# Cross attention interleaved with the next batch's front

## What was changed

The front of batch b+1 is cut into pieces, and the pieces stand in slots of the cross attention of batch b, on every engine. Tables say which piece stands in which slot (TensorE has two slots a pair, after each half of the scores). The front and the context's scores now have two banks each. A pair's scores are made in two halves of 375 columns, and a half of both units is masked by one instruction. Shift and exponent of a pair stand one slot behind its scores, transposes and copies two, weighing three; the ring has four rows. The last weighings, the scaling and the `w_o` projection of batch b are moved among the self attention of batch b+1, and five of the six groups of values among its units, where four were. The last two key groups stand behind the self-attention output projection. The front of the first batch and the cross attention of the last stand alone. The norms' square root goes from ScalarE to GpSimd (a power), and the store's issue from ScalarE to SyncE.

```diff
-V_SELF, V_FROM = 4, 5
+OUT_FROM, V_FROM, V_SELF = 3, 11, 5
+NRING = 4
+FRONT_PE = {0: [("turn_in", 0), ("turn_in", 1)],
+            **{2 + 2 * j + i: [("qkv", j, i)] for j in range(3 * NT) for i in range(2)},
+            **{14 + 2 * g + i: [("keys", g, i)] for g in range(4) for i in range(2)},
+            **{22 + g: [("turn_qk", g)] for g in range(3 * NT)},
+            **{28 + 2 * g + i: [("keys", 4 + g, i)] for g in range(2) for i in range(2)}}
+FRONT_DVE = {0: [("act_in", 0), ("act_in", 1)], 2: [("rotate", 0)], 3: [("rotate", 1)],
+             4: [("add_squares", 0)], 5: [("rotate", 2), ("add_squares", 1)], 6: [("rotate", 3), ("add_squares", 2)],
+             7: [("add_squares", 3), ("close_sums", 0)], 8: [("factors", 0)],
+             9: [("scale_qk", 0), ("scale_qk", 1)], 10: [("scale_qk", 2), ("scale_qk", 3)],
+             12: [("keys_turned", 0)], 13: [("keys_turned", 1)]}
+FRONT_ACT = {4: [("values", 0)], 7: [("values", 1)], 8: [("keys_out", 0)], 9: [("keys_out", 1)],
+             10: [("keys_out", 2)], 11: [("keys_out", 3), ("turned", 0)], 12: [("turned", 2)],
+             13: [("turned", 3)], 14: [("turned", 5)], 15: [("keys_out", 4)], 16: [("keys_out", 5)]}
...
+            def cross_scores(b, p, part):
+                if part == 1 or p >= 1:
+                    pe.wait_ge(cs_masked.sem, cs_masked.at(b, 2 * p + part))
+                for i in range(2):
+                    t, h = cross_unit(2 * p + i)
+                    rows = head_rows_of(h)
+                    mm = nc.tensor.matmul(bank[i][0:TT, 0:HC], q_t[rows, h // 4, t * TT:(t + 1) * TT],
+                                          k_t[rows, h // 4, part * HC:(part + 1) * HC], start=True, stop=True)
+                mm.then_inc(cs_done.sem, 1)
...
+            def middle(b, prev):
...
                 for g in range(N_HYP * NT):
+                    hyp_scores(b, g)
+                    if prev is not None and g == 1:
+                        cross_weigh(prev, NP - 2)
+                    if prev is not None and g in (1, 3):
+                        cross_turn(prev, NU - 2 + g // 2)
+                if prev is not None:
+                    cross_weigh(prev, NP - 1)
+                    turn_sums()
+                    spread_sums(prev, 1)
                 for u in range(NU + 4):
                     if u < N_SDOT:
+                        self_scores(b, u)
                     if 3 <= u < NU + 3:
+                        if u == 3 and prev is not None:
+                            pe.wait_ge(act_ready.sem, act_ready.at(prev, 3 * NT))
+                        self_turn(b, u - 3)
+                    if prev is not None and OUT_FROM <= u < OUT_FROM + NT * KC:
+                        cross_out_step(prev, u - OUT_FROM)
+                    if V_FROM <= u < V_FROM + V_SELF * KC:
+                        values_step(b, u - V_FROM, prev)
                     if u >= 4:
+                        self_weigh(b, u - 4)
...
+            def cross(b, following):
...
+                for p in range(NP + 1):
+                    if p >= 3:
+                        cross_weigh(b, p - 3)
                     if p >= 2:
+                        cross_turn(b, 2 * p - 4)
+                        cross_turn(b, 2 * p - 3)
+                    for part in range(2):
+                        if p < NP:
+                            cross_scores(b, p, part)
+                        if following is not None:
+                            front(following, 2 * p + part)
...
+            for k in range(2 * NP):
+                front(0, k)
+            middle(0, None)
+            with pe.Fori(0, B - 1) as b:
+                cross(b, b + 1)
+                middle(b + 1, b)
+            cross(B - 1, None)
...
         @block.vector
...
+            def cross(b, following):
+                if following is not None:
+                    dve.wait_ge(x_loaded.sem, x_loaded.at(following, 16))
+                    norm(following, x_in, 0)
+                queries_out(b)
+                for p in range(NP + 1):
+                    if p >= 1:
+                        shifted(b, 2 * p - 2)
+                        shifted(b, 2 * p - 1)
+                    if p < NP:
+                        masked(b, p, 0)
+                        masked(b, p, 1)
+                    if following is not None:
+                        front(following, p)
...
         @block.scalar
...
+                for p in range(NP + 2):
+                    if p >= 2:
+                        cross_turned(b, 2 * p - 4)
+                        cross_turned(b, 2 * p - 3)
+                    if 1 <= p <= NP:
+                        cross_exp(b, 2 * p - 2)
+                        cross_exp(b, 2 * p - 1)
+                    if following is not None:
+                        front(following, p)
```

More of the change, by code:

```diff
@@ L256, in weight, with next_inputs @@
                 sp.dma_start(dst[:], src.rearrange("(c p) n -> p c n", p=P)).then_inc(loaded, 16)
[L258 to L264, removed]
+            def next_inputs(b):
                 sp.wait_ge(xb_ready.sem, xb_ready.at(b, 1))
@@ new lines, in _ @@
+            weight(w_k, a["wk"], w_k_in)
+            sp.dma_start(ctx_t[:], batch_of(ctx_v, 0)).then_inc(ctx_loaded.sem, 16)
+            for dst, src in ((w_v, "wv"), (w_proj, "w_proj_t"), (w_q, "wq"), (w_o, "wo")):
+                weight(dst, a[src], weights_in)
+            next_inputs(0)
+            with sp.Fori(0, B - 2) as b:
+                store(b)
+                next_inputs(b + 1)
+            store(B - 2)
+            store(B - 1)
+            sp.wait_ge(x2_stored.sem, 16 * (B + 1))
@@ L273, in _, with turn_in @@
         @block.tensor
         def _(pe):
-            def k_group(b, g, n):
-                c, part = g // 2, g % 2
-                for kc in range(KC):
-                    mm = nc.tensor.matmul(bank[n % 4][:, 0:HC], w_k[:, kc, c * P:(c + 1) * P],
+            def turn_in(b, t):
+                pe.wait_ge(xn_ready.sem, xn_ready.at(b, t + 1))
+                for c in range(KC):
+                    mm = nc.tensor.transpose(bank[2 + t][:, c * TT:(c + 1) * TT], x_n[:, t, c * P:(c + 1) * P],
+                                             ident[0:TT, 0:TT])
+                mm.then_inc(in_tr.sem, 1)
@@ new lines, in qkv @@
+            def qkv(b, j, i):
+                t, part = j // 3, j % 3
+                if i == 0:
+                    pe.wait_ge(in_ready.sem, in_ready.at(b, min(j, 1) + 1))
+                    if j in (2, 3):
+                        pe.wait_ge(rot_parts.sem, rot_parts.at(b, j - 1))
+                    elif j == 4:
+                        pe.wait_ge(vs_ready.sem, vs_ready.at(b, 1))
+                    elif j == 5:
+                        pe.wait_ge(rot_parts.sem, rot_parts.at(b, 3))
+                for kc in (2 * i, 2 * i + 1):
+                    mm = nc.tensor.matmul(bank[2 + j % 2][0:TT, :], act_t[:, kc, t * TT:(t + 1) * TT],
+                                          w_qkv[:, kc, part * D:(part + 1) * D],
+                                          start=(kc == 0), stop=(kc == KC - 1))
+                if i == 1:
+                    mm.then_inc(qkv_done.sem, 1)
@@ L280, in k_group @@
                                           ctx_t[:, kc, part * HC:(part + 1) * HC],
                                           start=(kc == 0), stop=(kc == KC - 1))
[L282 to L289, removed]
+                if i == 1:
+                    mm.then_inc(k_done.sem, 1)
@@ new lines, in turn_qk @@
+            def turn_qk(b, g):
+                t, r = g // 3, g % 3
+                pe.wait_ge(qk_scaled.sem, qk_scaled.at(b, 2 * t + min(r, 1) + 1))
+                if g < 2:
+                    pe.wait_ge(k_ready.sem, k_ready.at(b, g + 3))
+                elif g == 3:
+                    pe.wait_ge(k_turned.sem, k_turned.at(b, 1))
+                else:
+                    pe.wait_ge(q_turned.sem, q_turned.at(b, {2: 1, 4: 2, 5: 3}[g]))
+                for c in range(KC if r < 2 else 2):
+                    src = qk[:, 2 * t + r, c * P:(c + 1) * P] if r < 2 else qk[:, 2 * t + c, D:D + P]
+                    mm = nc.tensor.transpose(bank[2 + g % 2][:, c * TT:(c + 1) * TT], src, ident[0:TT, 0:TT])
+                mm.then_inc(qk_tr.sem, 1)
@@ new lines, in front, with hyp_scores @@
+            def front(b, k):
+                for stage, *part in FRONT_PE.get(k, ()):
+                    if stage == "turn_in":
+                        turn_in(b, *part)
+                    elif stage == "qkv":
+                        qkv(b, *part)
+                    elif stage == "keys":
+                        keys_group(b, *part)
+                    else:
+                        turn_qk(b, *part)
+            def hyp_scores(b, g):
+                t, hh = g // N_HYP, g % N_HYP
+                nk = (t + 1) * TT
+                if g >= N_HYP:
+                    pe.wait_ge(arg_ready.sem, arg_ready.at(b, g - N_HYP + 1))
+                for c in (KC - 1, KC):
```

(224 more changed lines are left out.)

429 lines of the change are left out of this document (180 added, 249 removed).

## What the kernel has to compute

```python
x = x + attn(layernorm(x))        # qkv, rotary; 6 dot heads, 4 hyperbolic heads, 6 cosine heads; causal
x = x + xattn(layernorm(x), ctx)
x = x + experts(layernorm(x))     # untouched by the change

def xattn(x, y):                  # per batch: x 224 x 512, y 750 x 512, 16 heads of 32
    q, k, v = x @ Wq + bq, y @ Wk + bk, y @ Wv + bv
    att = scale * einsum('bthd,bThd->bhtT', q, k)
    att = softmax(att * mask - 1e10 * (1 - mask))
    return einsum('bhtT,bThd->bthd', att, v) @ Wo + bo
```

## Where the time went without the edit

| | us |
|---|---|
| median of the runs | 3416.88 |
| the profiled execution | 3412.75 |
| its span in the trace | 3411.0 |
| TensorE busy in the span | 2833.8 (83%) |
| VectorE busy | 1986.0 (58%) |
| ScalarE busy | 1200.5 (35%) |
| GpSimd busy | 1117.9 (33%) |
| one steady batch of attention, from one `w_o` projection (251.84) to the next (487.41) | 235.57 |

### Profiler output for the unedited kernel

One profiled execution on the slowest core, in us unless ns is written; L12 is line 12 of the kernel. 1 busy time (PEld: TensorE's weight loads), 2 busy tenths in 40 slices (PEclk: granted clock), 3 DMA queues, 4 the chain that ended last, 5 costly groups with the idle time before them and its releaser, 6 DMA issues. The chain is left out here.

```text
span 3411.0 us, 41292 instructions
## 1 busy us (share of the span) xinstructions
PE 2833.8 (83%) x12584; PEld 1564.2 (46%) x12584; DVE 1986.0 (58%) x5674; ACT 1200.5 (35%) x3125; POOL 1117.9 (33%) x1100
## 2 busy tenths in 40 slices
PE   7899899898888998998988559878787878787667
PEld 4464564554654645645556334333333334333222
DVE  3563654545635635645556446767675757576654
ACT  2353344334533632533344213323332333232222
POOL 2102001011011020010110116566666666667665
PEclk8999999999999999999999679999899989998888
DMA  4000000000000000000000129898989899989998
GB/s 145 19 2 12 19 13 1 19 12 1 19 12 19 1 12 19 11 2 19 7 1 1 49 84 364 288 354 329 366 330 372 330 371 335 370 325 365 334 386 324
DMA packets 156974, 515.00 MB, mean 151 GB/s; under 512 B 16848, under 2 KB 27088, under 8 KB 156720
## 3 DMA queue, kind: packets, MB, share of 16 engines
q0 software_dynamic: 129024, 469.82, 36.6%
q1 hardware_dynamic: 24192, 36.95, 3.2%
q10 hardware_dynamic: 3504, 5.19, 0.5%
HBM read 504.56 MB, written 7.34 MB: 150 GB/s over the span
## 5 line engine op out<-in xcount | busy, mean ns | idle before, releaser
L1228 PE MATMUL e_ps_out<-e_rows,e_diag 128*128 128x512 f32 x1792 | 886.7, 645 | 280.0 <-issue 188.3
L1185 POOL DMA_INDIRECT e_rows<-in_experts,e_idx x896 | 907.1, 1012 | 448.4 <-issue 266.0
L1228 PEld LDWEIGHTS e_ps_out<-e_rows,e_diag 128*128 128x128 f32 x1792 | 361.3, 207 | 756.4 <-issue 658.3
L1346 DVE CUSTOM_DVE_ANT_0 e_rows<-e_rows,xn_all 128x512 f32<-128x512 f32 x896 | 568.7, 688 | 172.2 <-DMA e_rows<-in_experts,e_idx 138.8
L1408 ACT ACTIVATE e_diag<-ident_f,e_weight 128x128 f32<-128x128 f32 x896 | 286.3, 390 | 548.5 <-DVE e_weight L1357 212.4
L832 POOL TENSOR_TENSOR rstd<-var_eps,minus_half 112x2 f32<-112x2 f32 x16 | 11.5, 718 | 1169.3 <-DVE var_eps L518 1169.3
L689 DVE SCALAR_TENSOR_TENSOR ring<-ps_s,mask 112x750 f32<-112x750 f32 x256 | 239.8, 937 | 120.7 <-PE ps_s L447 120.7
L459 PE MATMUL ps_t<-ident,ring 112*125 112x112 f32 x1536 | 244.5, 298 | 32.9 <-ACT prob_t L796 32.9
L796 ACT COPY prob_t<-ps_t 125x336 f32<-125x336 f32 x512 | 200.1, 444 | 197.8 <-PE ps_t L459 197.8
L699 DVE CUSTOM_DVE_ANT_0 ring<-ring,mask_bias 112x750 f32<-112x750 f32 x256 | 240.9, 941 | 47.9 <-DVE ring L689 47.9
L788 ACT ACTIVATE ring<-ring,neg_max 112x750 f32<-112x750 f32 x256 | 237.3, 927 | 53.8 <-DVE neg_max L699 52.7
(11 more groups left out here) (159 smaller groups left out, 3261.9 us busy)
## 6 DMA issues: line engine op xcount, KB each, us to landing
e_rows<-in_experts,e_idx POOLq DMA_INDIRECT x896
ctx_t<-in_ctx_t SPq DMA_DIRECT2D x8, 1500.0 KB, 6.6
e_w_q<-in_ffn_wq SPq DMA_DIRECT2D x16, 256.0 KB
x_in<-in_x SPq DMA_DIRECT2D x8, 448.0 KB, 3.6
x_dram<-x ACTq DMA_DIRECT2D x8, 448.0 KB, 3.2
out<-acc SPq DMA_DIRECT2D x14, 256.0 KB
w_qkv<-in_w_qkv_t SPq DMA_DIRECT2D x1, 3072.0 KB, 21.2
acc<-x_dram SPq DMA_DIRECT2D x1, 3072.0 KB, 10.9
```

Of the source, the lines that this page charges most:

```text
L1185: pool.indirect_dma_start(rows[:, v % RING, k, :], None, table[:, :], bass.IndirectOffsetOnAxis(ap=idx[:, e:e + 1], axis=0))\
L1228: mm = nc.tensor.matmul(ps_out[t % 2][:], diag[:, HU * (v % ND) + k, :], rows[:, v % RING, k, D:], start=(s == 0 and k == 0), stop=(s == S ...
L1346: last = nc.vector.tensor_tensor_reduce(down, down, xn_all[:, t, :], 1.0, 0.0, ALU.mult, ALU.add, hidden[:, b, k:k + 1])
```

## On the chip

Slower: a run takes 2.5% more time than it did.

The kernel after took 3497.68 us (median of 9, 3486.62 to 3513.19) against 3412.8 us (median of 10) for the kernel before on the same chip: a ratio of 1.0252, 95% interval 1.0231 to 1.0273. It is 85 us slower, where 3347 us was forecast.

What follows compares the result with a forecast made beforehand. The prediction took TensorE to bound the attention part, with about 24.8 us idle in a steady batch. From 3417 us it took 84 us for seven overlapped batches and added 14 us for the ends: about 3347 us, range 3290 to 3400.

Steps and rivals of the forecast that it cites:

- The forecast gain: Whole kernel: 12 us a batch net, 84 us over seven overlapped batches, less about 14 us at the ends.
- The sum: Whole kernel: 3417 - 84 + 14, about 3347 us, with 84 us from seven overlapped batches at 12 us each.
- a new wait: Ahead of the first self units, where VectorE scales the previous batch's outputs: about 3 us.
- What bounds the stretch: Attention part, steady batch: TensorE bounds it, busy 210.75 of 235.57 us; VectorE keeps up, perhaps 6 against 7 us.
- The tensor work stays the same: Attention part: only the order of tensor work changes, so only idle time and the lower clock's cost can be won.
- Mostly filled: Front's waits for copies, about 5 us, and the start of cross attention, about 3 us: should be mostly filled.
- The allowed wait: Where VectorE scales the previous batch's outputs, ahead of the first self units: a new wait of about 3 us.
- About 5 us a batch from the clock: Overlapped batches: about 5 us a batch come back from the clock, which was lower behind idle stretches.
- The ends: Last cross attention's uncovered wait between halves, 15 us at most, and first front alone on two banks: together about 14 us.
- The other side as forecast: Score halves' hand-over on one pair of banks, uncovered: 15 us a batch, about 3455 us; slower by over 0.5%: chance 0.09.

## Afterwards

### Why the prediction was wrong

**The main cause.** The new order made avoidable waits and added work to TensorE, and together these cost more than the idle time that the overlap won. In the seven overlapped batches TensorE waited 42.3 us for three copies of the front that ScalarE and VectorE had one slot too late; with these three moved one slot earlier alone, the kernel's ratio to the kernel before fell from 1.0252 to 1.0063. In the last cross attention, with no front beside it, TensorE waited 1.04 us in nearly every pair between the halves of its scores; with two more banks for the second halves there alone, that part took 100.2 instead of 133.0 us and the ratio was 1.0149. With both, and nothing else, it was 0.9981 (0.9966 to 0.9996): the loss is gone. The forecast gain was still missing, because TensorE was then busy 1540.4 us in the seven batches, 57.8 us longer than before the change, and this ate most of the 67 us of idle time that the overlap had won. With the front's projections and key groups kept whole as well, the ratio was 0.9880.

**The sum.** The forecast's terms for a batch, 5 and 3 us of waits filled and 5 us back from the clock, less 3 us for a new wait, make 10 us and not the 12 that it used. It let the seven batches win 84 us; they lost 42.3. Of these 126 us, 95 are busy time: 5 us less a batch was forecast, and 59.7 us more in all was measured. The rest is idle time.

**What bounds the stretch: right.** The forecast had TensorE bound in a steady batch, 210.75 of 235.57 us, with VectorE keeping up. After the change VectorE waited 53.3 us a batch for scores.

**"The tensor work stays the same": the step that failed most.** It is right in count and wrong in time: the forecast gave a changed order no price. A pair with a half projection after each half of its scores takes 8.74 us without any new wait, 0.5 us more than its parts; with the projection whole, so that one change between the 32-row scores and the 128-row matmuls falls away, it took 8.56 us. At 0.18 to 0.20 us a change, three more in each of 12 pairs and 7 batches are some 45 us of the 59.7 us of added busy time. An estimate that weighs each microsecond's busy time by the clock granted in it gives 49 us of added work at full clock, which agrees. The Trainium skill, "TensorEngine Tiling (Array Packing)", section "Key Properties", says that changing the tiling mode drains TensorE; the trace agrees, in that two halves of one mode in a row took 1.45 us where two separated halves took 2 x 0.81. What the 0.18 us are spent in, no run here shows. This price alone would have taken half of the 12 us a batch.

**"Mostly filled": the other step that failed.** The forecast let about 8 us of idle time a batch be filled and allowed for one new wait of 3 us, where the previous outputs are scaled. Measured, idle time fell by 17 us in seven batches, 2.5 us each. The allowed wait was smaller than forecast, 1.6 us. Old waits did shrink, as those for the turned queries (28.0 to 10.6 us in all) and for normalized rows (18.9 to 7.6 us). But the order of the copies on the other engines was not followed slot by slot. That order left waits of 1.7 and 1.6 us a batch at the transposes and made one of 2.9 us ahead of the hyperbolic scores. The start of cross attention was hardly filled: in one batch 3.24 and 1.03 us of waits stand there, where 0.64 and 2.99 us stood before. Its longer part came in the six batches in which VectorE sat idle for 5 us at the turn of its loop. With the three copies earlier, idle time fell to 109.4 us: then it is 64 us below the kernel before, 9.2 us a batch, more than forecast.

**"About 5 us a batch from the clock": wrong.** The granted clock in the seven batches was 0.94 before and 0.93 after. By the same estimate the lower level cost 91 us in them before the change and 102 us after, so 1.5 us a batch were lost. The low stretch at the start of cross attention stayed (0.82 from 413.85 to 433.07 us), and new ones came behind the new waits. Only with the two more banks, the earlier copies and the whole pieces together did the clock reach 0.96.

**The ends: right in kind, too small.** The forecast put 14 us for the uncovered hand-over (scores, mask, scores, mask on one pair of banks) in the last cross attention and for the first front together; it was 33.0 and 12.1 us. The wait was priced at 0.94 us a pair, 15 us at most, and this came true: 1.04 us was measured, and idle time in that part rose by 15.2 us. But its busy time rose by 17.8 us, with a clock of 0.81 against 0.91, which was not priced. The first front lost its 12.1 us for another reason than its two banks: the keys no longer come first, and TensorE begins at 31.21 us, where it began at 14.61 us. That is read from the rows; no run put the old order back.

**The other side as forecast: the wrong place.** Its 3455 us lies nearer to the measured time, but by luck. The loss was to come from the hand-over between the halves in the overlapped pairs, 15 us a batch. There projections and key groups cover it; it shows only beside the short transposes, 0.6 to 0.8 us a pair, and once, with 1.03 us, before the projections begin.

### What to carry to other kernels

When pieces of one stage are put into the slots of another, follow each engine's list through the tables, in order: a copy that stands one slot late in one engine's list stops the engine that runs ahead of it, and here three such entries cost 1.9 of the 2.5 points lost. Price each change between matmuls of different tile shape (here about 0.18 us at full clock) and make the pieces as large as the cover needs and no smaller. The last copy of the loop, which has no partner, needs its own buffering, because nothing covers the hand-over there.

### What the hardware showed unexpectedly

VectorE's shift, 0.94 us alone, took 1.83 and 1.44 us while GpSimd added and squared, and the squaring 1.30 us against 0.72 us before the change. Timeline of the kernel after, both engines:

```profile
459.79 1.27 POOL L1030 TENSOR_TENSOR qk<-rot 112x512 f32<-112x512 f32 x1 [14.21 <-DVE rot L657]
460.02 1.83 DVE L856 CUSTOM_DVE_ANT_0 ring<-ring,mask_bias 112x750 f32<-112x750 f32 x1
461.13 1.30 POOL L1035 TENSOR_TENSOR rot<-qk 112x320 f32<-112x320 f32 x1
...
461.78 1.44 DVE L856 CUSTOM_DVE_ANT_0 ring<-ring,mask_bias 112x750 f32<-112x750 f32 x1
```

The Trainium skill, "SBUF — State Buffer", section "Who interferes with whom", says that a VectorE instruction with two inputs in SBUF, the working memory, contends with a GpSimd instruction that reads it. A shift has two such inputs, and the lengthened rows agree. No wait of TensorE is listed for a shift, so it cost little here.

The clock is the other surprise: the same code in the seven batches took 1698.7 and 1714.7 us in two executions with the same idle time, so an effect of 14 us could be read from rows at full clock but not from the kernel's time. The stretch of transposes with the earlier copies took 16.1 us in some batches and 24.5 us in others, at 1.00 and 0.53 of the clock, though no wait in it was longer than 0.8 us.
